# Projections of a batch one step earlier in an eight-batch attention pipeline, with the first products of the second layer moved into the seventh step

## The edit

The stage A of a batch moves one step ahead of the step that copies its parts into the stacks: in step s, batch s+1 is transposed and projected (context at j = 2, x at j = 3, k at j = 4, q at j = 7), and its parts go into the stacks in step s+1. Step 1 projects batch 2 beside batch 1, and step 7 has no batch left to project. The statistics and the normalization of x move ahead by one step too. The projection to v comes at j = 1. The filling of the second and the third stack is split into one memset per head, and stands at other places of GpSimd's program. The first two unit products stand in step 7, four in step 8, six in step 9, and the third pair's none in the tail; six of them instead of four use the one bank `misc[2]`. The uses of the shared banks are regrouped.

```diff
@@ -45,6 +45,7 @@
 EPS = 1e-5
 
 STAGES = "ABCDE"
+LAG = {"A": -1, "B": 1, "C": 2, "D": 3, "E": 4}
 LAST = B + 1
 TAIL = B + 2
 
@@ -81,7 +82,7 @@
 
     def batch(self, stage):
 
-        lag = STAGES.index(stage)
+        lag = LAG[stage]
         if not 0 <= self.base - lag < B:
             return None
         return At(self.base - lag)
...
@@ -255,9 +256,9 @@
 
         USES = [
             [("o_a", "D", o_normed, 2, 1), ("o_b", "D", o_normed, 2, 2), ("o_nt", "D", ot_lo_done, 1, 1), ("y", "D", x2_done, 1, 1)],
-            [("c_t", "A", ct_lo_done, 1, 1), ("k", "A", k_lo_done, 2, 2), ("v", "B", v_done, 1, 1)],
-            [("max1", "C", max_t_copied, 2, 2), ("x_t", "A", x_t_copied, 1, 1), ("q", "A", q_lo_done, 2, 2),
-             ("max0", "B", max_t_copied, 2, 1), ("x2_t", "E", state_ready, 2, 2)],
+            [("max1", "C", max_t_copied, 2, 2), ("v", "B", v_done, 1, 1), ("c_t", "A", ct_lo_done, 1, 1),
+             ("k", "A", k_lo_done, 2, 2), ("x2_t", "E", state_ready, 2, 2)],
+            [("x_t", "A", x_t_copied, 1, 1), ("max0", "B", max_t_copied, 2, 1), ("q", "A", q_lo_done, 2, 2)],
         ]
 
...
@@ -291,7 +295,7 @@
 
         def uv_psum(n):
 
-            return misc[2] if n < TP else uv_bank[n % 2]
+            return misc[2] if n < TP + 2 else uv_bank[n % 2]
 
         weight_bank = [pv_bank, misc[0], pv_bank, misc[0]]
 
...
@@ -392,8 +396,8 @@
                 stack_keys(At(0), (o,))
 
             def step(st):
-                a, b, c = st.batch("A"), st.batch("B"), st.batch("C")
-                a = a if st.base >= 2 else None
+                b, c = st.batch("B"), st.batch("C")
+                n = At(st.base) if 2 <= st.base < B else None
                 if c:
                     store_max(c, 1)
                 if st.base == 1:
@@ -403,11 +407,11 @@
                     stack_queries(At(1), (1,))
                     stack_keys(At(1), (1,))
                     load(At(3))
-                if a:
-                    if a.base + 2 < B:
-                        load(At(a.base + 2))
-                    stack_queries(a, range(C))
-                    stack_keys(a, range(C))
+                if n:
+                    if n.base + 2 < B:
+                        load(At(n.base + 2))
+                    stack_keys(n, range(C))
+                    stack_queries(n, range(C))
                 if b and st.base > 1:
                     store_max(b, 0)
                 if st.base == 2:
...
@@ -439,9 +443,13 @@
                 for dst, src in pairs:
                     pool.dma_start(dst, src, allow_slow_non_contiguous=True).then_inc(done, 16)
 
-            def fill_second():
-                nc.gpsimd.memset(q_st[1][:, :, :].bitcast(FP32), 0.0).then_inc(q_zeroed[1], 1)
-                nc.gpsimd.memset(k_st[1][:, :, :].bitcast(FP32), 1.0).then_inc(k_ones[1], 1)
+            def fill_stacks(u):
+
+                for tile, value, done in ((q_st[u], 0.0, q_zeroed[u]), (k_st[u], 1.0, k_ones[u])):
+                    for h in range(HC):
+                        nc.gpsimd.memset(tile[:, h, :].bitcast(FP32), value).then_inc(done, 1)
+
+            def fill_values():
...
@@ -550,25 +556,30 @@
                     pool.wait_ge(st_ready, 16 * (B - 1))
                     unfold(0)
                 if st.base == 1:
+                    input_scale(At(2))
+                    normalize_input(At(2))
                     low_second(0, o_n, q_hi, q_lo, q_lo_done)
                     low_second(1, x_b, k_hi, k_lo, k_lo_done)
-                if st.base + 1 < B:
-                    n = At(st.base + 1)
+                    fill_stacks(2)
+                if st.base + 2 < B:
+                    n = At(st.base + 2)
                     input_scale(n)
                     normalize_input(n)
                 if d:
                     output_scale(d)
                     normalize_output(d)
                 if st.base == 1:
-                    fill_third()
+                    fill_others()
                     load_gates()
                 if st.base == 2:
                     load_ffn()
 
             input_scale(At(0))
+            pool.wait_ge(xn_done, 1)
+            fill_stacks(1)
             input_scale(At(1))
             normalize_input(At(1))
-            fill_second()
+            fill_values()
             run_steps(step)
 
...
@@ -754,12 +765,13 @@
                     pe.wait_ge(x_parts_done, 2 * (p + 1))
                 if n == 0:
                     pe.wait_ge(w1_split, 8)
-                    pe.wait_ge(max_t_copied, 2 * (B - 2) + 2)
-                elif n < TP:
+                    pe.wait_ge(q_lo_done, 2 * B)
+                    pe.wait_ge(max_t_copied, 2 * (B - 2) + 1)
+                elif n < TP + 2:
                     pe.wait_ge(uv_done, n)
-                elif n == TP:
+                elif n == TP + 2:
                     pe.wait_ge(s1_maxed, 16 * B)
-                elif n >= TP + 2:
+                elif n >= TP + 4:
                     pe.wait_ge(uv_done, n - 1)
                 i = 0
...
@@ -885,43 +892,57 @@
                         if c:
                             transpose_max(st, c, 1, "max1")
                     if j == 1:
-                        if st.base == 1:
-                            project_q(st, At(1))
-                        if a:
-                            transpose_x(st, a)
+                        if b and st.base > 1:
+                            project_v(st, b, 0)
+                            project_v(st, b, 1)
                         if d:
                             transpose_outputs(st, d, 1)
                         if st.base == LAST:
                             transpose_state(st, e)
-                    if j == 2 and a:
-                        project_q(st, a)
+                    if j == 2 and a and st.base > 1:
+                        transpose_context(st, a)
                     if j == 3:
-                        if st.base == 1:
-                            project_k(st, At(1))
                         if d:
                             transpose_normed(st, d)
-                        if a:
+                        if a and st.base > 1:
+                            transpose_x(st, a)
+                    if j == 4:
+                        if b and st.base > 1:
+                            transpose_max(st, b, 0, "max0")
+                        if a and st.base > 1:
                             project_k(st, a)
-                    if j == 4:
-                        if b:
-                            transpose_max(st, b, 0, "max0")
                     if j == 5 and d:
                         project_y(st, d)
                     if j == 6 and e and st.base < LAST:
                         transpose_state(st, e)
-                    if j == 5 and st.base == 1:
-                        project_v(st, b, 0)
-                    if j == 6 and st.base == 1:
-                        project_v(st, b, 1)
-                    if j == 7 and b and st.base > 1:
-                        project_v(st, b, 0)
-                        project_v(st, b, 1)
-                    if st.base == B and 2 <= j < 2 + TP:
-                        products(0, j - 2)
-                    if st.base == LAST and 1 <= j < 1 + TP:
-                        products(1, j - 1)
-                    if st.base == LAST and j >= 6:
-                        products(2, j - 6)
+                    if j == 7 and a:
+                        project_q(st, a)
+                    if st.base == 1:
+                        if j == 1:
+                            project_q(Step(0), At(1))
+                        if j == 2:
+                            project_k(Step(0), At(1))
+                        if j == 3:
+                            project_v(st, b, 0)
+                            project_v(st, b, 1)
+                            transpose_x(st, a)
+                        if j == 4:
+                            transpose_context(st, a)
+                            transpose_max(st, b, 0, "max0")
+                        if j == 6:
+                            project_k(st, a)
+                    if st.base == B - 1 and j >= 6:
+                        products(0, j - 6)
+                    if st.base == B:
+                        if 2 <= j < 4:
+                            products(0, j)
+                        if 5 <= j < 7:
+                            products(1, j - 5)
+                    if st.base == LAST:
+                        if 1 <= j < 3:
+                            products(1, j + 1)
+                        if j >= 4:
+                            products(2, j - 4)
                 if st.base == 2:
                     output_bias()
...
@@ -949,7 +970,6 @@
             transpose_outputs(tail, last, 0)
             layer1(0)
             transpose_state(tail, At(B - 2))
-            products(2, 2)
             transpose_outputs(tail, last, 1)
             layer1(1)
             layer2(0)
@@ -959,7 +979,6 @@
             project_y(tail, last)
```

(145 more changed lines are left out.)

1 line of the change is left out of this document (removed).

## What the kernel has to compute

```python
x = x + tanh(g_xattn) * xattn(layernorm(x), ctx, ctx)      # x, ctx: (8, 256, 256), float32
x = x + tanh(g_ffn) * ffn(layernorm(x))

# xattn: 16 heads of 16, softmax(q k^T / 4) v, projections Wq, Wk, Wv, Wo with biases
# ffn:
gf = global_net(x.mean(axis=1, keepdims=True))             # three small layers
out = x
for _ in range(3):
    tf = coupling_net(out)                                 # 256 -> 256 -> 128 -> 64 -> 1, gelu, then sigmoid
    coupling = 0.1 + adaptive_range * (0.7 * gf + 0.3 * tf - 0.5) * 2.0
    out = out + coupling * twist(out)                      # twist permutes and negates quarters of the row
```

## Baseline

| what | value |
|---|---|
| time, median of 3 executions | 267.17 us (266.41 to 269.35) |
| the profiled execution: its own time, its span | 267.34 us, 265.5 us |
| mean granted TensorE clock of that execution | 0.979 of full speed |
| PE busy | 241.5 us, 91% of the span |
| DVE (VectorE) busy | 195.3 us, 74% |
| ACT (ScalarE) busy | 168.7 us, 64% |
| POOL (GpSimd) busy | 125.2 us, 47% |
| chain that ended last, by engine | PE 77%, DVE 11%, ACT 4%, issue 3% |
| row maxima, L1326 on DVE | 128 of them, 683 ns each |
| projections, L617 on PE | 64 matmuls of one shape, 392 ns each |
| unit products, L767 on PE, share of the chain | 9% |

### Its profile

The page is one execution under the profiler, slowest core; times in us unless marked ns, Lnnn a source line. Parts: engine busy times, 40 slices in busy tenths (PEclk is TensorE's granted clock), DMA queues, the critical chain, the costliest instruction groups (busy, mean ns, idle before and its releaser), DMA issues.

```text
span 265.5 us, 5723 instructions
## 1 busy us (share of the span) xinstructions
PE 241.5 (91%) x1970; PEld 171.1 (64%) x1970; DVE 195.3 (74%) x478; ACT 168.7 (64%) x362; POOL 125.2 (47%) x166
## 2 busy tenths in 40 slices
PE   7787598999899999999899989999999898999970
PEld 6665365777678777677678657756675666565640
DVE  5589969689889889889869886641411429998885
ACT  2453458567667767767667767587676555656765
POOL 5497959213344253353330240095093599992002
PEclk9999779999999999999999999999999999999996
DMA  5853534524224224205204200000000000000045
GB/s 159 284 192 127 195 102 159 175 85 159 83 86 163 80 84 155 88 7 175 67 7 159 84 2 5 0 6 0 2 0 0 0 2 1 1 0 4 0 139 178
DMA packets 24727, 21.37 MB, mean 80 GB/s; under 512 B 3851, under 2 KB 24667, under 8 KB 24699
## 3 DMA queue, kind: packets, MB, share of 16 engines
q1 hardware_dynamic: 23162, 19.95, 22.5%
q10 hardware_dynamic: 1008, 0.92, 1.0%
q0 software_dynamic: 528, 0.14, 0.4%
HBM read 5.97 MB, written 2.10 MB: 30 GB/s over the span
## 4 chain that ended last, share of the span: by engine, by line
PE 77%; DVE 11%; ACT 4%; issue 3%; DMA 1%; ACTq 1%; POOL 1%; DVEq 1%; POOLq 0%
PE bank L617 18%; PE bank L719 11%; PE bank L652 10%; PE bank L767 9%; PE bank L796 8%; PE bank L611 6%; DVE neg_max L1326 5%; PE bank L660 5%; PE bank L787 4%; PE bank L805 3%; PE bank L745 2%; DMA x<-in_L_xattn_Wq_dram 1%; DVE max_parts L1337 1%; DVE x L1510 1%; PE bank L817 1%
## 5 line engine op out<-in xcount | busy, mean ns | idle before, releaser
L1326 DVE TENSOR_REDUCE neg_max<-bank 128x2 f32<-128x512 f32 x128 | 81.8, 683 | 13.5 <-PE bank L652 13.2
L1132 ACT ACTIVATE probs<-bank 128x512 f32<-128x512 f32 x128 | 69.8, 599 | 22.0 <-PE bank L660 21.5
L652 PE MATMUL bank<-k_st,q_st 63*128 63x256 f32 x256 | 47.6, 315 | 4.8 <-DVE neg_max L1326 2.4
L660 PE MATMUL bank<-q_st,k_st 64*128 64x256 f32 x256 | 47.5, 316 | 0.0
L652 PEld LDWEIGHTS bank<-k_st,q_st 63*128 63x128 f32 x256 | 34.1, 189 | 18.4 <-issue 10.7
L490 POOL TENSOR_TENSOR var_eps<-mean_var_all,eps 128x2 f32<-128x2 f32 x8 | 1.6, 202 | 82.6 <-DVE mean_var_all L1367 82.6
L660 PEld LDWEIGHTS bank<-q_st,k_st 64*128 64x128 f32 x256 | 33.6, 189 | 2.3 <-issue 2.0
L719 PE MATMUL bank<-probs,v_sl 128*32 128x256 f32 x512 | 34.6, 388 | 0.0
L796 PE MATMUL bank<-v_sl,w_sb 128*128 128x512 f32 x48 | 23.6, 614 | 0.5 <-ACT v_sl L1038 0.5
L536 POOL TENSOR_SCALAR xr<-x,mean_var_all,rstd_all 128x256 f32<-128x256 f32 x16 | 22.3, 1401 | 0.0
L719 PEld LDWEIGHTS bank<-probs,v_sl 128*32 128x32 f32 x512 | 13.4, 110 | 10.4 <-ACT probs L1132 0.6
(11 more groups left out here) (205 smaller groups left out, 522.8 us busy)
## 6 DMA issues: line engine op xcount, KB each, us to landing
q_st<-q_hi SPq DMA_DIRECT2D x32, 128.0 KB, 2.1
k_st<-k_hi SPq DMA_DIRECT2D x30, 128.0 KB, 2.1
x_in<-in_x_dram SPq DMA_DIRECT2D x8, 256.0 KB, 2.7
c_in<-in_ctx_dram SPq DMA_DIRECT2D x8, 256.0 KB, 3.2
q_st<-q_lo SPq DMA_DIRECT2D x16, 128.0 KB, 2.1
k_st<-k_lo SPq DMA_DIRECT2D x16, 128.0 KB, 2.1
out_dram<-x SPq DMA_DIRECT2D x4, 256.0 KB, 2.2
out_dram<-x SPq DMA_DIRECT2D x7, 128.0 KB, 1.8
```

The costliest lines, as they stand in the source:

```text
L652: return nc.tensor.matmul(psum[:, t * S:(t + 1) * S], q_st[b.ring][rows, j, t * P:(t + 1) * P], k_st[b.ring][rows, j, :], start=True, stop ...
L660: return nc.tensor.matmul(st_bank[e][:, i * S:(i + 1) * S], k_st[c.ring][rows, 2 * g + i, t * P:(t + 1) * P], q_st[c.ring][rows, 2 * g + i ...
L1132: nc.scalar.activation(probs[:, j % 4, 2 * e_row:2 * e_row + 2, :].rearrange("p i s -> p (i s)"), st_bank[e_row][:, :], ACT.Exp, scale=DK ...
L1326: nc.vector.tensor_reduce(neg_max[:, j // 4, i, j % 4, :], max_psum(b, j, i)[:, :].rearrange("p (t s) -> p t s", t=TC), AX.X, ALU.max, neg ...
```

## On the chip

The edit cost 4.2% of the run time.

The changed kernel takes 277.45 us (median of 5 executions, 276.69 to 278.19), the kernel before 266.41 us beside it (265.36 to 269.35). The ratio is 1.0415 with a 95% interval of 1.0374 to 1.0456: 11 us slower. The profiled execution has a span of 275.6 us against 265.5.

The account below looks back on a forecast made before the run. TensorE was taken to bind from step 2 on, VectorE step 1. The terms 1.3 + 2 - 2 + 2.3 + 2 gave about 5.6 us off 267.17, so 261.5 us, range 257.5 to 266.0.

Parts of the forecast that it names:

- Step 1 was to grow by 2 us: Step 1: 3.3 us of idle TensorE for 4.5 us of moved projections, VectorE gains about 1.6 us; growth of 2 us.
- 2.3 us of a slow cast: Step 2, VectorE: most of the cast's 2.80 us comes back because memsets are short and earlier; counted as 2.3 us.
- 2 us of clock: Step 2: with TensorE idling less before it, part of 3.3 us lost to the 0.85 clock returns; counted as 2 us.
- Step 7 was to lose 1.3 us: Step 7: projections of about 4.5 us leave, two unit products of 1.60 us each come in; about 1.3 us less.
- The tail was to lose 2 us: Tail: about 2 of 3.2 us saved as two unit products leave; the second stands beside the last batch's waits.
- The way to the other side: Step 1 takes 4.5 and 1.6 us unhidden, clock stays low: about 270.2 us; chance 0.08 for slower by over 1%.

## Review

### Why the prediction was wrong

The prediction was 261.5 us, about 5.6 us faster; measured was 277.45 us, 11 us slower than the 266.41 us beside it. The main cause is a load that was not moved with its user. The change takes the statistics of each batch (mean and variance of its x, on VectorE) one step earlier, but issues the load of that batch's x where it stood: for batch 3 in step 1 at 31.63 us, behind the transfers to the stacks and the store of the row maxima, while VectorE was ready for it at 29.4 us. VectorE, which binds step 1, stood idle for 5.31 us, TensorE for 4.71 us. With the loads of batch 3 issued earlier in step 1, and that of x for batch 4 behind them, the same kernel took 271.61 instead of 277.45 us. The reverse showed it too: with only the statistics of batch 3 moved into step 1, the kernel before took 271.04 instead of 266.86 us.

**Step 1 was to grow by 2 us; it grew by 8.65.** Two steps of the argument failed here.

- The prediction priced the moved work on TensorE and VectorE, and put the wait for the data of the moved statistics at nothing, without a reason. The trace before held the answer:

```profile
23.16 4.91 DVE L1326 TENSOR_REDUCE neg_max<-bank 128x2 f32<-128x512 f32 x8
...
29.02 0.59 SPq L320 DMA_DIRECT2D x_in<-in_x_dram  x1
```

VectorE ended its row maxima of step 1 at 28.1 us, and the load of x for batch 3 was issued only at 29.02 us. Statistics moved ahead of that point could only wait.

- The prediction took TensorE's 3.3 us of idle time in step 1 as room for 4.5 us of moved work. The size of the work was right: with the loads of batch 3 early and the clock at full speed, TensorE's busy time in step 1 rose by 4.2 us (9.09 to 13.29). But its idle time hardly fell (3.29 to 2.94), and the step took 16.23 us, 3.85 more than before. The gaps moved. In that kernel TensorE waits 1.3 us for ScalarE to empty a shared bank and 1.3 us for the residual part of the new batch's context, which VectorE reaches only after row maxima:

```profile
21.98 0.48 PE L628 MATMUL bank<-wkv_hi,ct_hi 128*128 128x256 f32 x2 [1.31 <-ACT x_b L1108]
...
27.78 0.47 PE L628 MATMUL bank<-ct_hi,wkv_hi 128*128 128x256 f32 x2 [1.29 <-DVE ct_lo L1292]
28.09 0.40 PE L628 MATMUL bank<-ct_hi,wkv_lo 128*128 128x256 f32 x2
28.33 0.40 PE L628 MATMUL bank<-ct_lo,wkv_hi 128*128 128x256 f32 x2
```

**Step 2 was to give back 2.3 us of a slow cast and 2 us of clock; it gave nothing.** The cast of the row maxima on VectorE, 2.80 us beside GpSimd's long memsets before, did become fast: it took 0.17 us, and none of the sixteen casts of this line took over 0.29 us in the changed kernel. The Trainium skill, in "SBUF — State Buffer", section "Who interferes with whom", says that a cast on VectorE can take a port pair shared with GpSimd, which one of the two holds for a whole instruction while the other fully blocks. The trace before agrees in part: the cast of 2.80 us began during a memset of 1.81 us and ended with the next one, of 1.80 us, but it did not come through between the two. What freed it was its distance from the memsets: in the changed kernel the last of them ends at 27.6 us and this cast stands at 37.69 us, and in the kernel before with only batch 3's statistics moved a cast behind the uncut memsets took 0.17 us as well. Whether cutting the memsets per head would help a cast beside them, no run shows. The clock of step 2 was 0.83 instead of 0.85, with the new wait of 4.71 us right ahead of the step. With the loads of batches 3 and 4 both issued early, step 2 took 19.87 us instead of 22.20, at the full clock, so 2.3 us did exist there; 1.5 us of it was spent by a lower clock in step 1 (17.71 us, against 16.23 with only the loads of batch 3 early).

**Step 7 was to lose 1.3 us; it lost nothing** (19.60 against 19.59, cut at the same instructions in both kernels). The prediction took 4.5 us for the projections that leave and 3.2 for the two unit products that come from the tail. With both loads early and the products left at their old places step 7 was 16.94 us: the leaving projections were worth 2.65 us, because without them TensorE is busy for only 15.60 us and waits for the rest, 0.8 us of it for row maxima on VectorE. The two products then cost 2.9 us and use up the gain.

**The tail was to lose 2 us; it lost 0.28.** It has 3.1 us less TensorE work (56.33 against 59.43), and waits instead. Beside ScalarE's table load (ACT_TABLE_LOAD) the kernel before had a product for TensorE, and the matmuls behind it did not wait:

```profile
196.35 1.28 ACT L1038 ACT_TABLE_LOAD   x1 [0.45 <-PE bank L787]
196.90 0.71 PE L767 MATMUL bank<-uv_hi,q_hi 128*128 128x512 f32 x2
...
199.05 0.41 PE L787 MATMUL bank<-ident,c_in 128*128 128x128 f32 x2
```

In the changed kernel the same load takes as long, only two short rounds of transposes stand beside it, and TensorE waits:

```profile
206.73 1.28 ACT L1057 ACT_TABLE_LOAD   x1 [0.45 <-PE bank L799]
...
209.44 0.41 PE L799 MATMUL bank<-ident,c_in 128*128 128x128 f32 x2 [1.48 <-ACT v_sl L1057]
...
221.01 0.66 PE L622 MATMUL bank<-ident,x2n 128*128 128x128 f32 x4 [1.01 <-DVE x2n L1522]
...
224.67 0.73 PE L779 MATMUL bank<-uv_hi,k_hi 128*128 128x512 f32 x2 [0.94 <-DVE k_lo L1420]
```

The other product stood beside the last batch's way from the output projection to its state. The prediction had seen the second of these covers and not the first.

The way to the other side that the prediction named, 270.2 us by unhidden work in step 1 and a low clock (its own terms add up to 270.4), was right in kind: with the two loads early the kernel took 271.61 us, with the products back at their old places as well 269.07. It was given little weight because idle time was counted as room, and it lacked the wait for the load, which is the larger half of the loss. Of the 11 us, taken off one after the other, about 6 are the two late loads, 2.5 the early products, and 2.7 what is left of the change. By the profiled executions, whose spans differ by only 1.6 us for that last part, step 1 is 5.4 us longer and steps 8 and 9 together 1.9, while step 7 is 2.65, step 2 2.3 and steps 3 to 6 0.8 us shorter. What lengthens steps 8 and 9 was not isolated.

### What to carry to other kernels

When work is moved ahead in a software pipeline, follow each moved instruction back to the transfer that feeds it, and compare its new time with the time at which that transfer is issued in the trace; the load has to move ahead with its user. Leave it more than its usual time to land: one load here took 6.5 us where another took 3.1. Idle time of the engine that is filled counts as room only if the added work has its inputs inside those gaps; here they moved, and 4.2 us of work made the step 3.85 us longer. Work that fills the waits of a latency chain, such as a table load or the last batch's normalization, is nearly free where it stands: two products with 3.1 us of work cost 0.3 to 0.6 us in the tail, and 2.9 us in a busy step.

### What was not expected of the hardware

The low granted clock of TensorE near steps 1 and 2 did not go away with the wait ahead of it; it moved. Before, it was 0.85 in step 2; in the changed kernel 0.83 in step 2, behind an idle time of 4.71 us; with the loads of batch 3 first, 1.00 in step 1 and 0.93 in step 2, behind an idle time of 3.90 us, where sixteen products with v took 1.93 us instead of 1.07. With x of batch 4 loaded early as well it fell in step 1, in the middle of the projection to k of batch 2, and not in step 2:

```profile
28.34 0.47 PE L633 MATMUL bank<-ct_hi,wkv_hi 128*128 128x256 f32 x2 [1.29 <-DVE ct_lo L1297]
28.65 0.54 PE L633 MATMUL bank<-ct_hi,wkv_lo 128*128 128x256 f32 x2
28.99 0.63 PE L633 MATMUL bank<-ct_lo,wkv_hi 128*128 128x256 f32 x2
...
33.77 0.38 PE L668 MATMUL bank<-k_st,q_st 63*128 63x256 f32 x1
```

A pair of matmuls goes from 0.40 to 0.63 us there, behind a wait of 1.29 us, and the granted clock from 28.7 to 31.5 us is 0.51, the lower of the two levels (1.2 and 2.4 GHz). With the products also back at their old places the low stretch begins two pairs later in the same projection. In the changed kernel, and with only the loads of batch 3 issued earlier, the same wait of 1.29 us stands ahead of the same matmuls and they keep 0.40 us. Yet from the start of step 1 to these matmuls TensorE had done the same in all four kernels, in 12.27 to 12.29 us. So what it did in this step does not tell where the low level comes; what does was not found. About 1.5 us of a gain in these steps can be lost to it, and executions of one kernel differ by as much: with only the loads of batch 3 earlier, the two at a mean clock of 0.992 took 272.8 us, the profiled one at 0.986 took 274.65.
